# Attention in a fused block: the output projection as three f32r products, and a last key block of 65 keys

## What was changed

The projection takes both its operands as a high part, rounded to f32r, and a low part, the rest, and adds three f32r products for each head in place of one f32 product. wo is read in the context stage and split there, on ScalarE (high) and VectorE (low), in eight pieces beside the last two bodies. The attention output is split as it leaves PSUM: ScalarE writes o_hi where it wrote o_t, and VectorE writes o_lo. `project` waits for o_lo, and inside a body stands one slot later. The last key block is cut to its 65 keys in the transposes, the splits and the products.

```diff
 def context_projections(...)
+                sp.dma_start(wo_raw[:, :, :], wo_dram.rearrange("(h p) n -> p h n", p=P)).then_inc(wo_loaded, 16)
...
+                def high_wo(x):
+                    heads = slice(x * WO_HEADS, (x + 1) * WO_HEADS)
+                    act.wait_ge(wo_loaded, 16)
+                    nc.scalar.activation(wo_hi[:, heads, :], wo_raw[:, heads, :], ACT.Copy).then_inc(wo_hi_done, 1)
...
                         copy_k(i, t)
+                        if not loads:
+                            high_wo(t + (TB if last else 0))
...
+                def low_wo(x):
+                    heads = slice(x * WO_HEADS, (x + 1) * WO_HEADS)
+                    dve.wait_ge(wo_hi_done, x + 1)
+                    nc.vector.tensor_tensor(wo_lo[:, heads, :], wo_raw[:, heads, :], wo_hi[:, heads, :].bitcast(F32),
+                                            ALU.subtract).then_inc(wo_lo_done, 1)
...
+                        if last:
+                            low_wo(t)
...
+                for x in range(TB, WO_PIECES):
+                    low_wo(x)
+                dve.wait_ge(wo_lo_done, WO_PIECES)
...
+def keys_of(blk):
+    return min(P, NKV_USED - blk * P)
...
 def attention(...)
-                sp.dma_start(wo[:, :, :], wo_dram.rearrange("(h p) n -> p h n", p=P)).then_inc(wo_loaded, 16)
...
 # ScalarE: high (pt_hi) and the output
+                    keys = slice(0, keys_of(blocks_of(qt, c)[-1]))
-                    nc.scalar.activation(pt_hi[:, k % RING, cols], ps_t[:, k % 2, cols], ACT.Copy).then_inc(hi_done, 1)
+                    nc.scalar.activation(pt_hi[keys, k % RING, cols], ps_t[keys, k % 2, cols], ACT.Copy).then_inc(hi_done, 1)
...
-                def copy_o(i, u):
+                def high_o(i, u):
                     act.wait_ge(pv_done, PV_CREDIT + i * 64 + 8 * u + 8)
...
-                    nc.scalar.activation(o_t[:, (u // 2) % 2, 2 * pp:2 * pp + 2, :],
+                    nc.scalar.activation(o_hi[:, (u // 2) % 2, 2 * pp:2 * pp + 2, :],
                                          ps_o[:, u % 2, 0:2 * P].rearrange("p (h q) -> p h q", h=2),
-                                         ACT.Copy).then_inc(o_copied, 1)
+                                         ACT.Copy).then_inc(o_hi_done, 1)
...
 # VectorE
+                def low_o(i, u):
+                    dve.wait_ge(o_hi_done, O_CREDIT + i * BODY_U + u + 1)
+                    if u % 2 == 0:
+                        dve.wait_ge(y_ready, YR_CREDIT + i * (BODY_U // 2) + u // 2 + 1 - 2)
+                    pp = u % 2
+                    nc.vector.tensor_tensor(o_lo[:, (u // 2) % 2, 2 * pp:2 * pp + 2, :],
+                                            ps_o[:, u % 2, 0:2 * P].rearrange("p (h q) -> p h q", h=2),
+                                            o_hi[:, (u // 2) % 2, 2 * pp:2 * pp + 2, :].bitcast(F32), ALU.subtract).then_inc(o_lo_done, 1)
...
                             if ahead and sp == 3:
                                 low(i, u + (s + 2) // 8, (s + 2) % 8)
-                            if s == 5 and u % 2 == 0 and u > 0:
+                            if s == 0 and u > 0:
+                                low_o(i, u - 1)
+                            if s == 6 and u % 2 == 0 and u > 0:
                                 add_y(i, u - 1)
+                    low_o(i, BODY_U - 1)
                     add_y(i, BODY_U - 1)
...
 # TensorE: transposes, products, project
-                            last = nc.tensor.transpose(ps_t[:, k % 2, at:at + P],
-                                                       prob[:, (2 * u + j) % PB, blk * P:blk * P + P], ident[:, :])
+                            last = nc.tensor.transpose(ps_t[0:keys, k % 2, at:at + P],
+                                                       prob[:, (2 * u + j) % PB, blk * P:blk * P + keys], ident[:, :])
...
+                        keys = slice(0, keys_of(blk))
-                        nc.tensor.matmul(out, v_hi[:, gi, vs], pt_hi[:, k % RING, cols], start=blk == (0 if qt else 1), stop=False)
+                        nc.tensor.matmul(out, v_hi[keys, gi, vs], pt_hi[keys, k % RING, cols], start=blk == (0 if qt else 1), stop=False)
...
                 def project(i, u):
...
-                    pe.wait_ge(o_copied, O_CREDIT + i * BODY_U + u + 1)
+                    pe.wait_ge(o_lo_done, O_CREDIT + i * BODY_U + u + 1)
+                    out = ps_o[:, u % 2, 256:512]
                     for h in range(GRP):
-                        hh = (i % 2) * (BODY_IT * GRP) + gi * GRP + h
-                        last = nc.tensor.matmul(ps_o[:, u % 2, 256:512], o_t[:, (u // 2) % 2, h, :],
-                                                wo[:, bass.ds(hh, 1), :].rearrange("p a n -> p (a n)"),
-                                                start=h == 0, stop=h == GRP - 1)
+                        hh = bass.ds((i % 2) * (BODY_IT * GRP) + gi * GRP + h, 1)
+                        a_hi, a_lo = o_hi[:, (u // 2) % 2, h, :], o_lo[:, (u // 2) % 2, h, :]
+                        b_hi = wo_hi[:, hh, :].rearrange("p a n -> p (a n)")
+                        b_lo = wo_lo[:, hh, :].rearrange("p a n -> p (a n)")
+                        nc.tensor.matmul(out, a_hi, b_hi, start=h == 0, stop=False)
+                        nc.tensor.matmul(out, a_hi, b_lo, start=False, stop=False)
+                        last = nc.tensor.matmul(out, a_lo, b_hi, start=False, stop=h == GRP - 1)
                     last.then_inc(y_ready, 1)
...
-                            if s == 0 and u % 2 == 0 and u > 0:
+                            if s == 1 and u % 2 == 0 and u > 0:
                                 project(i, u - 1)
                     project(i, BODY_U - 1)
```

More of the change, by code:

```diff
@@ L470, in _, with context_projections @@
                 body(LAST, True)
-def context_projections(nc, ctx_dram, wk_dram, wv_dram, kw_dram, q_dram, k_dram, v_dram, half, ident, operands):
+def context_projections(nc, ctx_dram, wk_dram, wv_dram, kw_dram, wo_dram, q_dram, k_dram, v_dram, half, ident, operands):
     NTILE = B * CT
@@ L480, in context_projections @@
     W = NKV * HD
+    WO_PIECES = 2 * TB
+    WO_HEADS = NH // WO_PIECES
+    _, _, _, _, _, wo_hi, wo_lo = operands
     with ExitStack() as ctx:
@@ L485, in context_projections @@
         w_lo = sb("w2_lo", [P, DC, 2 * W], F32R)
+        wo_raw = sb("wo_raw", [P, NH, D])
         kw_col = sb("kw_col", [P, 1])
@@ L503, in context_projections @@
         w_hi_done, w_lo_done = sem("w2_hi_done"), sem("w2_lo_done")
+        wo_loaded, wo_hi_done, wo_lo_done = sem("wo_loaded"), sem("wo_hi_done"), sem("wo_lo_done")
         c_hi_done, c_lo_done = sem("c_hi_done"), sem("c_lo_done")
@@ L756, in blocks_of @@
     return [k for k in (2 * c, 2 * c + 1) if (0 if qt else 1) <= k < KB]
+def keys_of(blk):
+    return min(P, NKV_USED - blk * P)
 def attention_operands(ctx, nc):
     sb, _, sem = scope(ctx, nc)
-    return sb("raw_q", [P, GRP, L]), sb("raw_k", [P, NK]), sb("raw_v", [P, KB * HD]), sem("kq_loaded"), sem("v_loaded")
+    return (sb("raw_q", [P, GRP, L]), sb("raw_k", [P, NK]), sb("raw_v", [P, KB * HD]), sem("kq_loaded"), sem("v_loaded"),
+            sb("wo_hi", [P, NH, D], F32R), sb("wo_lo", [P, NH, D], F32R))
 def load_kq(sp, it, q_dram, k_dram, operands):
-    raw_q, raw_k, _, kq_loaded, _ = operands
+    raw_q, raw_k, _, kq_loaded, _, _, _ = operands
     sp.dma_start(raw_q[:, :, :], q_dram[bass.ds(it, 1)].rearrange("a p h q -> p (a h) q")).then_inc(kq_loaded, 16)
@@ L771, in load_v, with attention @@
 def load_v(sp, it, v_dram, operands):
-    _, _, raw_v, _, v_loaded = operands
+    _, _, raw_v, _, v_loaded, _, _ = operands
     sp.dma_start(raw_v[:, :], v_dram[bass.ds(it, 1)].rearrange("a p k n -> p (a k n)")).then_inc(v_loaded, 16)
-def attention(nc, q_dram, k_dram, v_dram, wo_dram, x_sb, ident, ident_bf, mask_bf, operands):
-    raw_q, raw_k, raw_v, kq_loaded, v_loaded = operands
+def attention(nc, q_dram, k_dram, v_dram, x_sb, ident, ident_bf, mask_bf, operands):
+    raw_q, raw_k, raw_v, kq_loaded, v_loaded, wo_hi, wo_lo = operands
     with ExitStack() as ctx:
@@ L788, in attention @@
         pt_lo = sb("pt_lo", [P, RING, PC], F32R)
-        wo = sb("wo", [P, NH, D])
-        o_t = sb("o_t", [P, 2, GRP, P])
+        o_hi = sb("o_hi", [P, 2, GRP, P], F32R)
+        o_lo = sb("o_lo", [P, 2, GRP, P], F32R)
         piece_max = sb("piece_max", [P, 2, 4])
@@ L798, in attention @@
         ps_o = psum("ps_o", [P, 2, PC])
-        wo_loaded = sem("wo_loaded")
         kq_hi, kq_lo = sem("kq_hi_split"), sem("kq_lo_split")
@@ L812, in attention @@
         pv_done = sem("pv_done")
-        o_copied = sem("o_copied")
+        o_hi_done, o_lo_done = sem("o_hi_done"), sem("o_lo_done")
         y_ready, y_added = sem("y_ready"), sem("y_added")
@@ L902, in copy_o @@
                     pp = u % 2
-                    nc.scalar.activation(o_t[:, (u // 2) % 2, 2 * pp:2 * pp + 2, :],
+                    nc.scalar.activation(o_hi[:, (u // 2) % 2, 2 * pp:2 * pp + 2, :],
```

(35 more changed lines are left out.)

## What the kernel has to compute

```python
k_full = jnp.concatenate([k_ctx, k], axis=1)          # 1601 + 256 keys
v_full = jnp.concatenate([v_ctx, v], axis=1)
...
scores = jnp.einsum('blhd,bmhd->bhlm', q, k_full) * scale + mask
probs = jax.nn.softmax(scores, axis=-1)
out = jnp.einsum('bhlm,bmhd->blhd', probs, v_full)
out = out.reshape(B, L, NUM_HEADS * HEAD_DIM)
return out @ wo                                       # wo is [2048, 256]
```

## Baseline

| what | value |
|---|---|
| timed runs | median 3227.81 us |
| profiled execution, first to last instruction | span 3223.9 us |
| busy in the whole span | PE 90%, DVE 67%, ACT 63%, POOL 49% |
| 300 to 660 us (context projections), 360 us | PE 339.49, DVE 180.31, ACT 222.56 us busy; DMA share 0.65 |
| 1500 to 2200 us (attention), 700 us | PE 684.05, DVE 499.35, ACT 504.85, POOL 377.42 us busy; granted clock 1.00 |
| 1300 to 2500 us, subtraction of a 128x256 piece (L977, DVE) | mean 424 ns |
| 1300 to 2500 us, copy of a unit's output to o_t (L903, ACT) | mean 385 ns |
| project's matmul records (L1138), 673.4 to 2552.2 us | 512 records, weight loads alike |

### Its profile

One profiled execution on the slowest core, in us unless ns is written; L12 is line 12 of the kernel. 1 busy time (PEld: TensorE's weight loads), 2 busy tenths in 40 slices (PEclk: granted clock), 3 DMA queues, 4 the chain that ended last, 5 costly groups with the idle time before them and its releaser, 6 DMA issues. The chain is left out here.

```text
span 3223.9 us, 65738 instructions
## 1 busy us (share of the span) xinstructions
PE 2916.0 (90%) x18443; PEld 2458.6 (76%) x18444; DVE 2173.0 (67%) x4391; ACT 2039.8 (63%) x5203; POOL 1594.7 (49%) x2073
## 2 busy tenths in 40 slices
PE   5887999799999999999999999999999966599495
PEld 4665888588888888888888888888888833388463
DVE  7994444476677676677776677676777589766332
ACT  5664666577777776777677677677777456565121
POOL 6993333455555555555555555555555243465201
PEclk9998999899999999999999999999999878799598
DMA  4335666611111110111111011011010200342512
GB/s 133 115 117 153 203 203 204 208 34 50 45 44 40 45 51 33 45 51 34 44 51 44 34 51 45 33 51 45 33 51 14 82 1 0 113 147 80 189 43 78
DMA packets 253268, 245.07 MB, mean 76 GB/s; under 512 B 11769, under 2 KB 233473, under 8 KB 252929
## 3 DMA queue, kind: packets, MB, share of 16 engines
q1 hardware_dynamic: 237248, 223.15, 21.2%
q10 hardware_dynamic: 14144, 13.63, 1.5%
q0 software_dynamic: 1536, 4.20, 0.4%
HBM read 151.03 MB, written 89.92 MB: 75 GB/s over the span
## 5 line engine op out<-in xcount | busy, mean ns | idle before, releaser
L977 DVE TENSOR_TENSOR pt_lo<-ps_t,pt_hi 128x512 fp32r<-128x512 f32 (+1 forms) x1024 | 656.8, 641 | 383.2 <-ACT pt_hi L882 347.7
L882 ACT ACTIVATE pt_hi<-ps_t 128x512 fp32r<-128x512 f32 (+1 forms) x1024 | 571.4, 558 | 453.6 <-PE ps_t L1108 418.5
L1035 POOL TENSOR_SCALAR prob<-prob,inv_sum 128x512 f32<-128x512 f32 (+2 forms) x1024 | 640.1, 646 | 193.2 <-DVE inv_sum L968 193.2
L952 DVE TENSOR_REDUCE piece_max<-ps_s 128x1 f32<-128x512 f32 (+2 forms) x1024 | 626.5, 622 | 158.1 <-PE ps_s L1096 134.2
L871 ACT ACTIVATE prob<-ps_s,neg_max 128x512 f32<-128x512 f32 (+2 forms) x1024 | 649.9, 635 | 73.9 <-DVE neg_max L959 65.9
L1108 PE MATMUL ps_t<-ident,prob 128*128 128x128 f32 x3712 | 573.6, 273 | 30.5 <-DVE pt_lo L977 30.5
L1127 PE MATMUL ps_o<-pt_hi,v_hi 128*128 128x256 f32 x1856 | 596.9, 322 | 0.0
L1108 PEld LDWEIGHTS ps_t<-ident,prob 128*128 128x128 f32 x3712 | 459.6, 141 | 103.9 <-DVE pt_lo L977 36.3
L1129 PE MATMUL ps_o<-pt_hi,v_lo 128*128 128x256 f32 x1856 | 523.4, 282 | 0.0
L1128 PE MATMUL ps_o<-pt_lo,v_hi 128*128 128x256 f32 x1856 | 522.5, 282 | 0.0
L1091 PE MATMUL ps_s<-k_hi,q_hi 128*128 128x512 f32 (+2 forms) x1024 | 399.5, 390 | 25.2 <-DVE k_lo L992 12.1
(11 more groups left out here) (234 smaller groups left out, 5458.9 us busy)
## 6 DMA issues: line engine op xcount, KB each, us to landing
v_scratch<-v_out SPq DMA_DIRECT2D x120, 256.0 KB, 2.5
raw_k<-k_scratch SPq DMA_DIRECT2D x32, 960.0 KB, 5.2
raw_v<-v_scratch SPq DMA_DIRECT2D x32, 960.0 KB, 4.7
k_scratch<-k_out SPq DMA_DIRECT2D x104, 256.0 KB, 2.6
q_scratch<-out_t SPq DMA_DIRECT2D x64, 256.0 KB, 2.6
raw_q<-q_scratch SPq DMA_DIRECT2D x32, 512.0 KB, 3.4
c_raw<-in_ctx_t ACTq DMA_DIRECT2D x52, 256.0 KB, 2.8
raw_t<-in_ctx_t SPq DMA_DIRECT2D x24, 512.0 KB, 4.1
```

The costliest lines, as they stand in the source:

```text
L882: nc.scalar.activation(pt_hi[:, k % RING, cols], ps_t[:, k % 2, cols], ACT.Copy).then_inc(hi_done, 1)
L952: nc.vector.tensor_reduce(piece_max[:, n % 2, p:p + 1], ps_s[:, p, lo - p * PC:hi - p * PC], AX.X, ALU.max).then_inc(max_ready, 1)
L977: nc.vector.tensor_tensor(pt_lo[:, k % RING, cols], ps_t[:, k % 2, cols], pt_hi[:, k % RING, cols].bitcast(F32), ALU.subtract).then_inc(lo ...
L1035: nc.gpsimd.tensor_scalar(prob[:, n % PB, lo:hi], prob[:, n % PB, lo:hi], inv_sum[:, n % PB:n % PB + 1], 1.0, ALU.mult, ALU.mult).then_inc ...
```

## Expected

The prediction took TensorE to set the pace in the attention stage and summed -21 + 60 - 3 + 2 = +38 us, about 3265 us. It forecast 3264 us, 8 times in 10 between 3238 and 3280, slower at 0.86.

## On the chip

Change in run time: +2.2%.

The changed kernel takes 3299.8 us (median of 4, 3295.06 to 3301.89), the kernel before 3227.68 us beside it: a ratio of 1.0223, 95% interval 1.0209 to 1.0238, slower by 72 us. The profiled execution took 3298.99 us, and its span is 3296.7 us (3223.9 before).

What follows compares the result with a forecast made beforehand.

Steps and rivals of the forecast that it cites:

- The projection at a body's end starts 4.1 us later, and 14 returns of the loop cost 58 us: Loop body's end, attention stage: the projection waits for low_o, which VectorE takes after the next body's pt_lo; 58 us lost.
- TensorE's passage to its next body comes behind the projection and adds to the wait: Loop body's end: TensorE's loop end follows the late projection, so 4.1 us less the 0.32 already counted is lost.
- 64 projections save 0.32 us each, 21 us: Attention stage: twelve f32r products take about 1.41 us instead of 1.73 us for four f32 products, saving about 21 us.
- In mid body the projection moves one slot later, which hides low_o: Inside a loop body of the attention stage: standing one slot later, the projection does not wait for low_o.
- 0 to 5 us from the last key block: Attention stage: cutting the last block to 65 keys saves 0 to 5 us, as transposes and products still stream full columns.
- 0 to 5 for the splits of wo: Context stage: loading wo and 16 short splits beside a busy TensorE cost 0 to 5 us.

## Looking back

### Why the prediction was right in its direction and missed in its size

The main cause of the 72 us is the late start of the projection at each body's end. There the change puts VectorE's low_o, for which the projection waits, behind a pt_lo that waits for ScalarE's next body. In the trace VectorE takes up low_o at 1639.21, behind that pt_lo of 1638.60, though ScalarE's o_hi was done by 1635.72. With those two exchanged and nothing else the kernel took 3232.13 us instead of 3299.8; and the kernel before, with only its body-end projection made to wait for that pt_lo, went from 3227.09 to 3281.63 us. Point by point:

- *The projection at a body's end starts 4.1 us later, and 14 returns of the loop cost 58 us.* Right, in the mechanism and nearly in size. On average over the 14 returns the projection starts 4.43 us after the copy's start, before 0.44: 4.0 us later, 56 us. With TensorE's wait filled by matmuls without use, the kernel took 50.5 us more than with low_o first (3282.65 and 3232.13), at about as many falls of the clock (6 and 5 of 14 ends in the profiled executions); low_o itself, 0.46 us of the chain in either order, makes up the rest.
- *TensorE's passage to its next body comes behind the projection and adds to the wait.* Right: from the copy's start to the next body it takes 8.39 us on average in the changed kernel, before 4.53.
- *The granted clock.* This was missing from the sum. After over 4 us of idleness the clock stood at 0.50 at the body's end, and at 10 of 14 ends for about 5 us more of work in the next body. With the wait filled by matmuls 17 us came back. The Trainium skill, in "TensorE: Matmul & The Clock Gate", section "HAM oscillation — how this bites in real kernels", tells of an idle stretch in each pass of a loop that takes the clock down in each pass; the changed kernel's trace, with a fall at all 14 ends, agrees.
- *64 projections save 0.32 us each, 21 us.* The size was nearly right (1.73 to 1.43 us, 0.30), but only the three of each body that do not stand at its end count in full: 48 times 0.30 is 14 us. At the body's end TensorE goes on hardly sooner for a shorter projection: from the projection's start to the next body it was 4.09 us on average before and 4.01 with low_o first.
- *In mid body the projection moves one slot later, which hides low_o.* low_o is hidden, but add_y moved with the projection, and that was not priced. It delays a row maximum and through it TensorE, 0.71 us per body in three places, 11 us in 16 bodies. With low_o first and add_y back in its old slot the kernel took 3211.51 us, 12 less than the kernel before on that chip (part of it the clock's, see the table); with low_o first alone it was 5 us more than before.
- *0 to 5 us from the last key block, 0 to 5 for the splits of wo.* The low end held in both. The block of 65 keys alone measured a ratio of 0.9997 (0.9988 to 1.0007), and the attention stage's first scores start at 623.34 us against 623.31.

What the clock costs can be read from the bodies of the profiled executions, by where the clock was low (13 bodies timed in each, mean length in us):

| kernel | ends of 14 at which the clock falls | bodies it leaves alone | bodies it reaches into |
|---|---|---|---|
| before | 3, into the next body | 119.90 | 121.48 |
| changed | 14, of which 10 into the next body | 123.68 | 125.94 |
| changed, wait filled | 6, into the next body | 123.59 | 125.21 |
| changed, low_o first | 5, into the next body | 120.09 | 121.75 |
| changed, low_o first, add_y one slot earlier | none | 119.42 | none |

In the changed kernel 10 bodies pay 2.26 us, 23 us in all, where 3 bodies of the kernel before pay 5: a net 18 us, next to the 17 measured.

The steps that failed are thus three terms of the sum: the clock (17 us, put at nothing), the move of add_y (11 us, put at nothing) and the projections at body ends (counted as gain, so that 14 us came of the 21). With the late start at 56 us, the measured terms make 56 + 17 + 11 - 14 = 70 us of the 72.

### What to carry to other kernels

An instruction that another engine waits for must not stand, in its own engine's order, behind one that waits for the next pass of the loop: here the exchange of two VectorE instructions was worth 68 us. When an operation moves a slot, look at what else moves with it and what it then stands in front of; when a busy engine is made to wait on every pass, read its granted clock behind the wait too.

### What the runs showed of the hardware that was not expected

- The passage from one loop body to the next takes an engine about 2 to 2.7 us in these traces (ScalarE idles 2.25 to 2.53 us before its first pt_hi in the changed kernel, TensorE 2.04 to 2.65 with the wait filled). TensorE's runs beside slow matmuls: with the projection at half clock and at full clock the next body starts 3.95 and 4.03 us after the projection on average. The Trainium skill, in "Runtime: NRT & Kernel Launch", section "Instruction fetch mechanics", says that a taken branch can leave the prefetched instructions and force a fetch before execution goes on. The idle stretch is in the rows; that it is this fetch, no run here shows.
- The low clock lasted for different times after like waits: at one body end of the changed kernel it was over when the next body began, at another it went on for some 5 us, and the bodies behind were 123.9 and 125.8 us long. The kernel before with the late projection alone pays less for it, as there it is over within 3.4 us of the next body's start. Why the low stretches differ so, and why the clock also falls at some body ends without a long wait (3 of 14 in the kernel before), stays open.
